# Between the edge part and the node part of a graph network layer: row 0 summed on chip, barriers removed, work moved

## The chip, the cores and the metric

One core of a Trainium2 chip runs the whole program. The metric is the device time of one execution, in microseconds; several executions are timed and the median is given. TensorE (PE) multiplies matrices into PSUM banks, VectorE (DVE), ScalarE (ACT) and GpSimd (POOL) work on tiles, SyncE (SP) issues DMAs. Each engine has its own instruction stream, written out by hand, and waits for others on semaphores.

## The reference, cut to what matters

```python
# x: 10000 x 512, 5000 edges sorted by dst, edge_attr 5000 x 64
def gnn(x, src, dst, edge_attr):             # called with layernorm(x)
    h = mish(concat([x[src], x[dst], edge_attr]) @ W1 + b1)
    messages = mish(h @ W2 + b2)
    agg = segment_sum(messages, dst, 10000)
    u = mish(concat([x, agg]) @ W3 + b3)
    return layernorm(x + u @ W4 + b4) * gamma + beta

def ffn(x):                                  # y0 = x[0]; 9999 RK4 steps, dt = 1/9999
    y0 = x[0]
    f = lambda z: tanh(tanh(z @ W1.T + b1) @ W2.T + b2) @ W3.T + b3
    return all 10000 states of  y' = f(y)  from y0

x = x + gnn(layernorm(x), ...)
x = x + ffn(layernorm(x))
```

The second part needs only row 0 of the first part's result: the layer-normed row 0 starts a differential equation along all 10000 rows, and its states are added to the rows.

## The kernel before, in words

Float32 values are split into a high and a low part, and each large product is three passes on PE. The program has three stretches.

**Edge loop.** Ten blocks of 500 edges (`NE` = 10, `P` = 125 partitions by `S` = 4 tiles). Per block: `layer1` (gathered rows of x and the attributes times W1), `window` (last message part of the block before, transposes of the next block's gathered rows, combine) and `layer2` (times W2). The messages are multiplied by the lower half of W3 already here; `combine` (L1592) multiplies by `same`, a 0/1 matrix that sums the edges of one tile that go to the same node. ACT copies the sums to `zsum` (`sums_out`, L790), and POOL adds them to the rows of a DRAM table `message_sums` by an indirect DMA (`scatter`, L640). Each scatter waits for the one before. DVE makes the row numbers `sum_row_i` (`sum_rows_out`, L1217) only when the scatters of the block before have read the old ones, and then the low parts `zl` (`z_low`, L1224). The table starts out as the bias b3, filled from `b3_bc` by SP (L438).

**Between.** Every engine drains and waits at `edges_over`. Then comes row 0: SP loads its sums `row_agg` from the table, PE turns them to columns (`to_columns`, L1647), the update layers of row 0 follow as small products (L1681 for the second one), DVE makes y0 by two layer norms. The equation is solved in the 32 hidden units (`H`): its right-hand side is a function of a 32-vector along time. `PICARD` = 9 rounds on 16 nodes of time give coefficients `V` (34 x 32). PE expands them to a guess for all 10000 times, 4 groups of 32 partitions by `T` = 2500 times (L1714), into `A_guess`. From the guess 20 stage products (4 stages by `NC` = 5 chunks of `C` = 500 times) make the RK4 slopes, all steps side by side; DVE's scans (`running_sum`, L1378) sum them to `Pex`. The check compares the sums with the guess: products `M_six` times `Pex` (`own_part`, L1734), DVE's subtraction (L1422) and maximum (L1425) per chunk, and a flag that says whether all deviate by less than `TOL`. If not, `If` runs all 10000 steps one after the other. The sums go to the DRAM table `sums_by_time`. Every engine drains and waits at `scan_over`.

**Node loop.** Twenty blocks of 500 nodes, four units `q` each (`nodes(j, b)` on every engine, called by `run_nodes`, L389). A unit n works on several things with fixed lags: statistics of x tile n+6, normalising n+5, transposing n+4 (`turn_tile`, L1772, then `xTh` on ACT and `xTl` on DVE), first update product of n (`update1`, L1776) and its mish on ACT (L997 to L1022) and DVE, second product (`update2`, L1787) of n-5, the FFN's step sums (`steps_lhs`, L1033, L1518) once per block. The loop starts two blocks early, so that the first units hold only the work on x.

The order on an engine is that of the code. One wait on `o_loaded` counts all loads of the between part together, the broadcast of `times` among them:

```python
act.wait_ge(s["o_loaded"], 16 * O_LOADS)                       # L926
dve.wait_ge(s["scattered"], 16 * S * i)                        # sum_rows_out
sp.wait_ge(s["edges_over"], 5)                                 # L489, and so on each engine
```

## Time and profile before

| what | us |
|---|---|
| median of 3 timed runs | 1314.37 (1312.96 to 1316.1) |
| the profiled execution: own time | 1312.93 |
| its span in the profile | 1311.2 |
| PE busy | 1148.2 (88%), 5355 products |
| DVE busy | 792.6 (60%) |
| ACT busy | 852.3 (65%) |
| POOL busy | 617.1 (47%) |

### The profile page before, as it was taken

To read this page: it belongs to the slowest core of one execution; us is meant where nothing else is said; L and a number is where in the kernel's file an instruction comes from. 1 tells how busy PE (TensorE), PEld (TensorE's weight loads), DVE (VectorE), ACT (ScalarE), POOL (GpSimd) and SP (SyncE) were. 2 spreads that over 40 slices of the span, in tenths; PEclk is the share of its full clock that TensorE was granted. 3 is DMA by queue.
4 is the path that set the end of the run, shared out by engine and by line. 5 is a ranking of instruction groups with operands and counts; after the bars stand their busy time and mean duration, and the time that the engine had idled before them with its cause. 6 is when DMAs were issued, how large, how long until landed. Compare 5 with 4: busy or idle time off the path is not lost.

```text
span 1311.2 us, 18876 instructions
## 1 busy us (share of the span) xinstructions
PE 1148.2 (88%) x5355; PEld 915.7 (70%) x5355; DVE 792.6 (60%) x1581; ACT 852.3 (65%) x1374; POOL 617.1 (47%) x756
## 2 busy tenths in 40 slices
PE   0669999999999999965349489999999999999994
PEld 0558888888888888744124168888888888888883
DVE  2557756666566565332226757777777777777754
ACT  1558768677677687442026277787778877787761
POOL 4330532423414411112000146777777877777777
PEclk9779999999999999976558689999999999999998
DMA  6797423323314321411403234556646664666433
GB/s 167 266 323 281 90 57 72 90 43 76 92 32 94 73 52 23 105 25 26 93 1 94 71 104 120 139 172 179 168 131 178 176 170 132 178 168 180 117 101 94
DMA packets 85811, 155.78 MB, mean 119 GB/s; under 512 B 45460, under 2 KB 48730, under 8 KB 77974
## 3 DMA queue, kind: packets, MB, share of 16 engines
q1 hardware_dynamic: 51204, 124.32, 33.2%
q0 software_dynamic: 34560, 30.90, 11.5%
q8 instruction: 21, 0.34, 0.1%
q14 instruction: 26, 0.21, 0.1%
HBM read 102.04 MB, written 52.97 MB: 118 GB/s over the span
## 4 chain that ended last, share of the span: by engine, by line
PE 77%; DMA 8%; ACT 5%; DVE 5%; POOL 3%; issue 2%; SPq 0%; POOLq 0%; DVEq 0%; ACTq 0%
PE bank L1529 31%; PE bank L1571 16%; PE bank L1784 16%; DMA message_sums<-zsum,sum_row_i 5%; PE bank L1533 5%; PE bank L1780 2%; PE bank L1731 1%; PE bank L1826 1%; PE bank L1724 1%; DMA times<-in_time_rule_dram 1%; DMA rows<-in_x_dram,dst_cur 1%; POOL rows L635 1%; POOL yb L727 1%; PE bank L1714 1%; PE bank L1597 1%
## 5 line engine op out<-in xcount | busy, mean ns | idle before, releaser
L645 POOL DMA_INDIRECT message_sums<-zsum,sum_row_i x40 | 80.9, 2023 | 237.2 <-DMA message_sums<-zsum,sum_row_i 174.3
L1571 PE MATMUL bank<-fTh,W1h 128*128 128x500 f32 x360 | 140.8, 391 | 12.2 <-DVE W1l L1054 12.2
L1529 PE MATMUL bank<-W4h,uTh 128*125 128x512 f32 x320 | 131.8, 412 | 0.0
L1784 PE MATMUL bank<-xTh,W3ah 128*128 128x500 f32 x320 | 131.7, 412 | 0.0
L1529 PE MATMUL bank<-W4l,uTh 128*125 128x512 f32 x320 | 126.6, 396 | 0.0
L1529 PE MATMUL bank<-W4h,uTl 128*125 128x512 f32 x320 | 126.4, 395 | 0.0
L1571 PE MATMUL bank<-fTh,W1l 128*128 128x500 f32 x320 | 125.5, 392 | 0.0
L1571 PE MATMUL bank<-fTl,W1h 128*128 128x500 f32 x320 | 125.4, 392 | 0.0
L1784 PE MATMUL bank<-xTh,W3al 128*128 128x500 f32 x320 | 125.3, 392 | 0.0
L1784 PE MATMUL bank<-xTl,W3ah 128*128 128x500 f32 x320 | 124.8, 390 | 0.0
L713 POOL TENSOR_SCALAR var_eps<-mv 125x2 f32<-125x2 f32 (+1 forms) x91 | 17.4, 191 | 216.9 <-DVE mv L1489 133.7
L997 ACT ACTIVATE mish<-bank 128x500 f32<-128x500 f32 x80 | 46.9, 586 | 93.8 <-PE bank L1784 93.8
L732 POOL TENSOR_TENSOR ob<-ob,yb 125x512 f32<-125x512 f32 x80 | 103.2, 1290 | 7.9 <-POOL yb L727 2.0
L1474 DVE TENSOR_TENSOR xTl<-bank,xTh 128x500 fp32r<-128x500 f32 x80 | 54.3, 679 | 85.0 <-ACT xTh L1001 85.0
L727 POOL TENSOR_TENSOR yb<-yb,gamma_bc 125x512 f32<-125x512 f32 x80 | 104.0, 1300 | 0.0
L740 POOL TENSOR_TENSOR xnb<-xraw,b_bc 125x512 f32<-125x512 f32 x80 | 103.5, 1294 | 0.0
L1485 DVE SCALAR_TENSOR_TENSOR u<-mish,bank 128x500 f32<-128x500 f32 x80 | 54.0, 675 | 67.0 <-ACT mish L1010 67.0
L1571 PEld LDWEIGHTS bank<-fTh,W1h 128*128 128x128 f32 x360 | 68.6, 190 | 26.3 <-issue 12.4
L1533 PE MATMUL bank<-ident,rows 125*128 125x125 f32 x320 | 45.3, 291 | 40.7 <-ACT rows L780 35.2
L624 POOL COPY src_cur<-src_all 125x4 int32 (+1 forms) x10 | 1.9, 187 | 159.7 <-PE bank L1533 159.7
L1529 PE MATMUL bank<-W3h,msgh 128*125 128x512 f32 x160 | 67.7, 423 | 9.7 <-DVE msgl L1133 6.8
L1026 ACT ACTIVATE yb<-yb,shift,rstd 125x512 f32<-125x512 f32 x80 | 64.1, 801 | 16.8 <-POOL shift L721 16.8
(256 smaller groups left out, 3211.3 us busy)
## 6 DMA issues: line engine op xcount, KB each, us to landing
message_sums<-b_bc SPq DMA_DIRECT2D x20, 1024.0 KB, 10.8
xraw<-in_x_dram SPq DMA_DIRECT2D x40, 448.0 KB
agg<-message_sums SPq DMA_DIRECT2D x20, 896.0 KB
ob<-in_x_dram SPq DMA_DIRECT2D x20, 896.0 KB
out_dram<-ob SPq DMA_DIRECT2D x20, 896.0 KB
tmp<-in_L_gnn_W_dram SPq DMA_DIRECT2D x4, 1024.0 KB, 6.8
steps_in<-sums_by_time SPq DMA_DIRECT2D x60, 62.5 KB
attr<-in_edge_attr_dram SPq DMA_DIRECT2D x20, 125.0 KB
```

Source lines behind the costliest of these rows:

```text
L645: nc.gpsimd.indirect_dma_start(message_sums[:, :], bass.IndirectOffsetOnAxis(ap=sum_row_i[:, q:q + 1], axis=0), zsum[:, q, :], None, compu ...
L727: nc.gpsimd.tensor_tensor(yb[:, w, :], yb[:, w, :], gamma_bc[:, :], ALU.mult).then_inc(s["yg_done"], 1)
L732: nc.gpsimd.tensor_tensor(ob[:, c, w, :], ob[:, c, w, :], yb[:, w, :], ALU.add).then_inc(s["yx_done"], 1)
L740: nc.gpsimd.tensor_tensor(xnb[:, c, w, :], xraw[:, c, w, :], b4_bc[:, :], ALU.add).then_inc(s["xnb_done"], 1)
L997: nc.scalar.activation(mish[:, k, :], banks[q][:, 0:R], ACT.Exp).then_inc(s["ne_done"], 1)
L1026: nc.scalar.activation(yb[:, w, :], yb[:, w, :], ACT.Identity, bias=shift[:, f, 1:2], scale=rstd[:, f, 1:2]).then_inc(s["yn_done"], 1)
L1474: nc.vector.tensor_tensor(xTl[:, c, :, cols], turned_of(4), xTh[:, c, :, cols].bitcast(f32), ALU.subtract).then_inc(s["xt_lo"], 1)
L1485: nc.vector.scalar_tensor_tensor(u[:, k, :], mish[:, k, :], 1.0, banks[q][:, 0:R], ALU.subtract, ALU.mult, reverse0=True).then_inc(s["u_do ...
L1529: op = nc.tensor.matmul(to, l, r, start=(m == 0), stop=(m == len(passes) - 1))
L1533: op = nc.tensor.transpose(to, of, ident[0:P, 0:P])
L1571: op = nc.tensor.matmul(banks[m][:, 0:R], l, r, start=(n == 0), stop=(n == len(passes) - 1))
L1784: op = nc.tensor.matmul(banks[m][:, 0:R], l, r, start=False, stop=(n == len(passes) - 1))
```

## The change

- **Row 0 on chip.** `same` gets a 126th column, 1 where dst is 0, so row 125 of `zsum` holds a tile's sum for node 0. DVE adds it to row 125 of `b3_bc` after each combine (`row0_add`); PE turns that to columns.
- **No barriers.** `edges_over` and `scan_over` go. SBUF is laid out by offsets, and each reuse waits for what it needs.
- **Last edge block.** The row numbers of the last block have a buffer of their own, `sum_row_last`. The split of the update weights, row 0's layer norm and the products for M and the slope move into the last block's `window` and `layer2`. The sixteen small products of row 0's first update go between `layer2` and `messages` on PE.
- **Loads.** The constants are loaded near the start; `times` isn't loaded any more, `ruleT` is laid out in four groups.
- **First node block.** Its four x tiles are loaded behind `row_steps` 8, their statistics stand in the last edge block, the normalising before y0, and the four transposes in the first four Picard rounds.
- **Packed guess.** `V` is repeated to a 128 x 128 block diagonal matrix, so that a chunk of the guess is one product.
- **Check in the node units.** A chunk is `M_one` times the scaled `Pex` plus `V_minus` times `ruleT` in one bank, and one maximum on DVE. Chunks 0 to 2 stand in unit 2 of block 0, chunks 3 and 4 in unit 3; flag and `If` at the start of block 1.
- **Step sums.** `steps_in` for block j-1 is loaded during block j and copied in its unit 1 (before: block j in unit 3 of block j).

```diff
-            sp.wait_ge(s["layer_up"], 2 * KD * (NE - 1) + KD)
+            sp.wait_ge(s["groups_up"], NT * NE)
             for n in range(2):
                 sp.dma_start(node_staging[:, n, :, :], node_pieces[n][0]).then_inc(...)
-            sp.drain().then_inc(s["edges_over"], 1)
-            sp.wait_ge(s["edges_over"], 5)
-            sp.dma_start(row_agg[:, :], message_sums[0:1, :]).then_inc(s["row_agg_in"], 16)
...
-            for g in range(G):
-                sp.dma_start(times[H * g:H * (g + 1), :], time_rule[KV - 1:KV, g * T:(g + 1) * T].to_broadcast([H, T])
-                             ).then_inc(s["o_loaded"], 16)
+            sp.wait_ge(s["row_steps"], 8)
+            sp.wait_ge(s["n_lo"], 1)
+            for h in range(2):
+                x_load(0, 0, h)
...
-                    if h == 0 and has(j, 0, 0):
-                        if has(j, 0, -S):
-                            sp.wait_ge(s["steps_lo"], j)
-                        steps_load(j)
+                    if h == 0 and has(j, 0, -S):
+                        if has(j, 0, -2 * S):
+                            sp.wait_ge(s["steps_lo"], j - 1)
+                        else:
+                            sp.wait_ge(s["rhs_hi"], 4)
+                        steps_load(j - 1)
...
+            def row0_add(i, q, first=False):
+                if first:
+                    dve.wait_ge(s["table_filled"], 16 * FILLS)
+                dve.wait_ge(s["c_out"], S * i + q + 1)
+                if not first:
+                    wait_apart(dve, s["row0_sum"], S * i + q)
+                nc.vector.tensor_tensor(b3_bc[96:P + 1, :], b3_bc[96:P + 1, :], zsum[96:P + 1, q, :], ALU.add).then_inc(s["row0_sum"], 1)
...
+            nc.vector.tensor_tensor(sum_row_last[:, :], sum_row[:, :], dcol_f[:, :], ALU.add).then_inc(s["sumrow_made"], 1)
+            for h in range(2):
+                dve.wait_ge(s[X_IN[0][h]], 32)
+                for q in (2 * h, 2 * h + 1):
+                    nc.vector.bn_stats(stats[:, q, 0, :], xraw[:, 0, q, :]).then_inc(s["xs_done"], 1)
+            z_low(NE - 1, 0)
...
+            to_columns(b3_bc[96:P + 1, :], ident[96:P + 1, P:P + 1], 2, (s["row_steps"], 9))
...
+                nc.tensor.matmul(banks[1][0:H, 0:G * NQ].rearrange("h (g c) -> h g c", g=G), fW2[0:H, 0:H],
+                                 gq[:, :].unsqueeze(1).to_broadcast([H, G, NQ]), start=True, stop=True).then_inc(s["q_w"], 1)
...
+            for it in range(S):
+                picard(it)
+                if it == 0:
+                    pe.wait_ge(s["y0_wide"], 3)
+                    for k in range(KD):
+                        op = nc.tensor.matmul(banks[6][:, 0:H], y0b3_wide[:, k, :], fW1T[:, k, 0:H], start=(k == 0), stop=(k == KD - 1))
+                    op.then_inc(s["wide_up"], 1)
+                pe.wait_ge(s["xn_done"], it + 1)
+                if it:
+                    pe.wait_ge(s["xt_lo"], it)
+                turn_tile(4, xraw[:, 0, it, :], "xt_up")
...
-                for g in range(G):
-                    at = g * T + c * C
-                    op = nc.tensor.matmul(banks[c % 4][H * g:H * (g + 1), 0:C], V[0:KV, :], ruleT[:, at:at + C],
-                                          start=True, stop=True)
+                nc.tensor.matmul(banks[(5, 6, 7, 3)[c % 4]][:, 0:C], V_guess[:, :], ruleT[:, c * C:(c + 1) * C],
+                                 start=True, stop=True).then_inc(s["ag_up"], 1)
...
+            def deviation(c):
+                if c == 0:
+                    pe.wait_ge(s["pg_made"], 1)
+                if c >= 3:
+                    pe.wait_ge(s["an_max"], c - 2)
+                cols = slice(c * C, (c + 1) * C)
+                nc.tensor.matmul(banks[5 + c % 3][:, 0:C], M_one[:, :], Pex[:, cols], start=True, stop=False)
+                nc.tensor.matmul(banks[5 + c % 3][:, 0:C], V_minus[:, :], ruleT[:, cols], start=False, stop=True).then_inc(s["an_up"], 1)
...
+                        if isinstance(j, int) and j == 0:
+                            for part in ((), (), (0, 1, 2), (3, 4))[q]:
+                                deviation(part)
                         update1(b, q)
+                        if isinstance(j, int) and j == 0 and q == 0:
+                            offsets()
```

The order of the instructions moves in three places. First DVE at the end of the last edge block, where the row numbers, the statistics of x and the low part `zl` of the messages stand. Before:

```order
L1209 TENSOR_REDUCE n_earlier<-same_earlier 125x4 [waits seg]
L1210 TENSOR_SCALAR to_spare<-dcol_f,spare_row 125x4
L1212 TENSOR_SCALAR n_earlier<-n_earlier 125x4 [waits seg]
L1214 TENSOR_TENSOR sum_row<-to_spare,n_earlier 125x4 [waits seg]
L1222 TENSOR_TENSOR sum_row_i<-sum_row,dcol_f 125x4 [waits scattered,seg]
L1226 TENSOR_TENSOR zl<-bank,zh 125x512 [waits z_hi] x4
```

Now:

```order
L1290 TENSOR_SCALAR n_earlier<-n_earlier 125x4 [waits seg]
L1292 TENSOR_TENSOR sum_row<-to_spare,n_earlier 125x4 [waits seg]
L1391 TENSOR_TENSOR sum_row_last<-sum_row,dcol_f 125x4 [waits seg]
L1393 COPY row_cols<-bank 128x4 [waits row_steps]
L1397 BN_STATS stats<-xraw 125x6 [waits x_in]
L1397 BN_STATS stats<-xraw 125x6
L1397 BN_STATS stats<-xraw 125x6 [waits x_in1]
L1397 BN_STATS stats<-xraw 125x6
L1313 TENSOR_TENSOR zl<-bank,zh 125x512 [waits z_hi]
```

The row numbers no longer wait for `scattered`; between them and the first `zl` stand four statistics that wait for the x loads, and the four `zl` no longer follow each other.

Second PE at the end of the last block's second layer (L1529 before, L1670 now, with `h1h` and `W2h`), ahead of the message products (`W3h` and `msgh`). Before:

```order
L1529 MATMUL bank<-h1h,W2h 128x500
L1529 MATMUL bank<-h1l,W2h 128x500
L1529 MATMUL bank<-h1h,W2l 128x500
L1529 MATMUL bank<-W3h,msgh 125x512 [waits c_out,lo_done]
L1529 MATMUL bank<-W3l,msgh 125x512
L1529 MATMUL bank<-W3h,msgl 125x512
```

Now:

```order
L1670 MATMUL bank<-h1l,W2h 128x500
L1670 MATMUL bank<-h1h,W2l 128x500
L1792 MATMUL bank<-fW1T,fW 128x128 [waits o_mats_in]
L1792 MATMUL bank<-fW1T,fW 128x128 x3
L1796 MATMUL bank<-fb,fW1T 128x1 [waits o_consts_in]
L1796 MATMUL bank<-fb,fW1T 128x1 x3
L1802 MATMUL bank<-row_cols,node_staging 128x1 [waits n_staged,row_steps]
L1802 MATMUL bank<-row_cols,node_staging 128x1 x15
L1670 MATMUL bank<-W3h,msgh 125x512 [waits c_out,lo_done]
L1670 MATMUL bank<-W3l,msgh 125x512
```

The products for M (`fW1T`, `fW`), the slope (`fb`) and row 0's first update (`row_cols`) now stand between the two.

Third PE behind the running sums. Before, with the check in one go, then the flag and the branch, and the barrier behind them:

```order
L1736 MATMUL bank<-Pex,M_six 128x500 [waits scan_done] x3
L1744 MATMUL bank<-Pex,groups_before 128x1 [waits scan_done]
L1746 MATMUL bank<-off,M_six 128x1 [waits of_done]
L1736 MATMUL bank<-Pex,M_six 128x500 [waits scan_done,an_dev]
L1751 MATMUL bank<-ident,devtop 1x128 [waits dv_top]
L1753 TENSOR_LOAD flag [waits flag_made]
L1753 ISA x2
L1754 COMPARE_AND_BRANCH
L1755 UNCONDITIONAL_BRANCH
```

Now, in unit 3 of node block 0 (L1674 turns an x tile, L1904 and L1905 are one chunk of the check, L1931 and L1935 are `update1`):

```order
L1674 MATMUL bank<-ident,xraw 128x125 [waits xt_lo,xn_done]
L1674 MATMUL bank<-ident,xraw 128x125 x3
L1904 MATMUL bank<-Pex,M_one 128x500 [waits an_max,st_zs,xt_lo]
L1905 MATMUL bank<-ruleT,V_minus 128x500
L1904 MATMUL bank<-Pex,M_one 128x500 [waits an_max]
L1905 MATMUL bank<-ruleT,V_minus 128x500
L1931 MATMUL bank<-ident,agg 128x125 x4
L1935 MATMUL bank<-xTh,W3ah 128x500
L1935 MATMUL bank<-xTl,W3ah 128x500
```

The products of chunks 3 and 4 stand between the turn of the next tile and the unit's own update and wait for a maximum each (`an_max`); those of chunks 0 to 2 stand likewise in unit 2 and wait for the scaled sums. Flag and branch come only after the fourth update.

## Rows read from the trace of the kernel before

**Rows 1.** Page, busy tenths of TensorE in 40 slices of the span.

```profile
PE   0669999999999999965349489999999999999994
```

**Rows 2.** Windows by stage: busy per engine (instructions), granted clock, DMA share, GB/s.

```profile
642.00:652.00 10.00, 0.28 (x1) 0.00 (x0) 2.90 (x3) 1.15 (x2) 0.00 (x0) 0.62 0.21 45
...
684.00:693.00 9.00, 8.48 (x40) 1.66 (x40) 3.16 (x5) 2.14 (x3) 0.00 (x0) 0.50 0.00 0
...
698.00:726.00 28.00, 28.00 (x66) 12.19 (x65) 20.29 (x34) 20.71 (x34) 0.00 (x0) 0.98 0.27 74
...
744.00:758.00 14.00, 4.30 (x16) 2.83 (x16) 6.74 (x15) 7.21 (x10) 5.55 (x16) 0.50 0.25 74
...
758.00:764.00 6.00, 5.99 (x17) 4.87 (x18) 0.73 (x2) 0.35 (x1) 2.97 (x5) 0.50 0.25 78
...
949.00:956.00 7.00, 7.00 (x36) 5.81 (x35) 4.96 (x10) 5.44 (x9) 5.71 (x8) 1.00 0.00 1
```

**Rows 3.** Chain of waits, 560 to 800: start us, us, what.

```profile
618.55 9.45 DMA message_sums<-zsum,sum_row_i
...
635.61 12.25 DMA times<-in_time_rule_dram
...
764.14 0.59 ACT mish L997
```

**Rows 4.** Timeline of PE, 574 to 666: start, us, work, [idle before <-releaser].

```profile
574.03 0.79 PE L1529 MATMUL bank<-W3h,msgh 128*125 128x512 f32 x1 [6.84 <-DVE msgl L1133]
...
587.37 0.79 PE L1597 MATMUL bank<-zh,same 125*125 125x512 f32 x1 [4.96 <-DVE zl L1226]
...
604.68 6.98 PE L1661 MATMUL bank<-row_cols,node_staging 128*128 128x1 f32 x32 [0.25 <-DVE row_cols L1282]
...
631.08 1.83 PE L1651 MATMUL bank<-one_col,row_agg 1*128 1x1 f32 x8 [19.41 <-DMA row_agg<-message_sums]
...
636.34 5.93 PE L1681 MATMUL bank<-node_staging,row_cols 128*1 128x512 f32 x8
...
662.66 1.87 PE L1693 MATMUL bank<-y0b,fW1T 128*128 128x1 f32 x8 [0.26 <-DVE y0b L1358]
...
665.60 0.26 PE L1703 MATMUL bank<-rule,V 34*32 34x16 f32 x2 [0.56 <-DVE V L1362]
```

**Rows 5.** Timeline of DVE, last edge block and row 0.

```profile
586.55 0.16 DVE L1222 TENSOR_TENSOR sum_row_i<-sum_row,dcol_f 125x4 int32<-125x4 f32 x1 [9.31 <-DMA message_sums<-zsum,sum_row_i]
...
652.59 0.67 DVE L1331 TENSOR_TENSOR row_y<-bank,row_norm_b 1x512 f32<-1x512 f32 x1
```

**Rows 6.** Timeline of PE, guess and first stage products.

```profile
683.92 8.56 PE L1714 MATMUL bank<-ruleT,V 34*32 34x500 f32 x40 [0.27 <-DVE V L1365]
...
693.28 5.37 PE L1731 MATMUL bank<-gst,fW 128*128 128x500 f32 x6 [0.80 <-DVE A_guess L1368]
```

**Rows 7.** Timeline of DVE, last scans and first node statistics.

```profile
729.70 2.62 DVE L1378 TENSOR_TENSOR_SCAN Pex<-zeros,Pex,Ssum 128x500 f32<-128x500 f32 x2
...
744.26 0.69 DVE L1479 BATCH_NORM_STATS2 stats<-xraw 125x6 f32<-125x512 f32 x1 [1.35 <-PEq L1768]
```

**Rows 8.** Timeline of PE, check and first node block.

```profile
735.73 2.03 PE L1736 MATMUL bank<-Pex,M_six 128*128 128x500 f32 x2 [2.33 <-DVE gst L1422]
...
747.57 1.07 PE L1533 MATMUL bank<-ident,xraw 125*128 125x125 f32 x4 [5.15 <-ACT xraw L1015]
...
786.62 0.48 PE L1529 MATMUL bank<-W4h,uTh 128*125 128x512 f32 x1
```

**Rows 9.** Timeline of DVE, one window of an edge block.

```profile
449.60 0.69 DVE L1226 TENSOR_TENSOR zl<-bank,zh 125x512 fp32r<-125x512 f32 x1 [1.98 <-ACT zh L788]
```

**Rows 10.** Timeline of POOL, after the first barrier.

```profile
629.84 0.21 POOL L681 MEMSET blocks<- 128x128 f32 x1 [9.30 <-POOLq L677]
```

**Rows 11.** Timeline of SP, a node block in steady state.

```profile
944.07 1.24 SPq L519 DMA_DIRECT2D steps_in<-sums_by_time  x3
```

**Rows 12.** Timeline of ACT, the same node block.

```profile
951.00 0.59 ACT L997 ACTIVATE mish<-bank 128x500 f32<-128x500 f32 x1 [1.45 <-PE bank L1784]
```

951 lines of the change are left out of this document (537 added, 414 removed).

## Prediction

> **What bounds the kernel now.** I first read the page's forty slices for TensorE [rows 1]: two long stretches at 9 (edge loop, node loop) with a valley between them, slices 18 to 24. The windows by stage show what the valley is: PE idle, or busy at a granted clock of 0.50, which is the 1.2 GHz level, and only in the stages of the time steps at 0.98 [rows 2]. In both loops PE is the bound and the change takes nothing from PE there, so only the valley counts. The chain of waits says what fills it: the last scatter (618.55, 9.45 us), and a load of `times` (635.61, 12.25 us) [rows 3]. Then I followed PE and VectorE through the valley [rows 4 to 8]. All places below are in the time of this profile; the sum is made against its own 1312.93 us, which is 1.4 below the median of 1314.37.
>
> **Part a, tail of the edge loop and row 0.** Before, PE waits 6.84 us for the last message part and starts the products at 574.03; after two tiles it waits 4.96 for `zl`, because VectorE stood 9.31 us for a scatter ahead of one small operation, `sum_row_i` at 586.55 [rows 4, 5]. The last combine follows 13.1 us after the first of 587.37. Then the row chain waits for the last scatter, the barrier and a load: PE sees `row_agg` at 631.08 and is done 1.83 later, at 632.9 [rows 4].
> After, `sum_row_last` needs no scatter, but VectorE waits for the first x block before `zl` instead. That load stands on SP behind the sixteen small products of `row_steps` 8. They took 6.98 us at half clock [rows 4] and now run, with the two products before them, in PE's wait for the messages. I put their end, and the start of the messages, at 575.5 (574 if they all fit; 578.5 if all are slow). For 1 MB of x only a bound is there: from 5 us on, if it is much quicker than `times`, to that load's 12.25 [rows 3]. I take 7.5, as most of it can be read while the last half lands: 583; four `bn_stats` of 0.69 [rows 7] and `zl` give the first combine at 586.4, between 584 and 591. Behind it I take 11.4 instead of 13.1: the third tile's twelve products no longer follow a long idle time, so they run at the rate of the fast clock. Last combine 597.8; copy, row-0 addition and four column products end at 600.4. That is 632.9 to 600.4, **-32.5** (-27 to -36).
>
> **Part b, row 0 to Picard.** Before, 632.9 to 665.60 is 32.7 us. In it the row's product ends at 642.3 (636.34 + 5.93), while VectorE starts on it at 652.59 [rows 4, 5]: 10.3 us stand behind the `times` load, as one wait counts all loads. PE is all but idle there (0.28 of 10 us [rows 2]). `times` is no longer loaded and the other loads are early, so the 10.3 goes. The products for M and slope ahead of the row's product move to part a, about 1.8. What stays is 1.6 of small steps, 5.93, and 13.0 from 652.59 to 665.60: 20.6. **-12.1** (-9 to -15, the product faster if the clock is up).
>
> **Part c, Picard.** Nothing is hidden on PE here: each of nine rounds is a chain through PE, ACT and VectorE. Added are one wide product group like that of 662.66 (1.87) and four tile turns of 1.07 [rows 4, 8], of which I hide 0.1 each in the wait for V. The second product and its tanh have 64 columns instead of 16; I take 0.14 per round, from the 0.26 that PE has for a 16-column one [rows 4], so 1.3. 1.9 + 3.9 + 1.3 = **+7.1** (+3 if turns slip into the waits; +9).
>
> **Part d, guess.** Forty 34x32 products take 8.56 us at clock 0.50 although PE is busy 8.48 of 9 us [rows 2, 6]. Five 128x128 products replace them: at half clock 1.7 each, the same pace (two halves of a stage product are 5.37/3 = 1.8 [rows 6]); at full clock half. Packing V costs one product and three VectorE operations, +1.0. I take the clock to rise during the guess or the first stage products, as it did 5.8 us after the denser stage products began at 693.28 (the 698:726 window has 0.98 [rows 2]): -1.3 on the guess, -2.4 on the stage's first three. **-2.7** (+1.0 if it stays low; -6).
>
> **Part e, from the scans to the node loop.** The last scan ends at 732.3 [rows 7], the first product of the second update layer starts at 786.62 [rows 8]: 54.3 us. The check of five parts, the flag and the barrier took until 744.26 [rows 7], four turns with PE waits of 5.15 and less until 758, at clock 0.50 [rows 2, 8]. All four turns go (they are in part c), and the first update product runs beside the scans. But I don't count the 26 us from 732 to 758 as gain, because new waits take their place. ACT's first unit stands behind the normalising of tile 4, and its statistics behind the last scan on VectorE: 0.7 for each of two, POOL and ACT as before, so ACT starts at 735.5. ACT's unit was (786.62 - 764.14)/5 = 4.5 us [rows 3, 8]; PE has one update, some 3 us, for it and is idle for the rest. Parts 0 to 2 of the check now stand ahead of the third update on PE, two products each. One such product took 1.0 at half clock in each of two halves (735.73 [rows 8]), so 3.4 to 4 a part cold, 1.7 warm: 5 us. Parts 3 and 4 need a free bank, so VectorE's first reduction, which stands behind the third unit's `uTl`: PE idles 5 us, then runs parts 3 and 4 and the fourth update cold, some 10.8. By units: 735.5, 740.5, update to 742.4, 746.8, check to 748, update 751.1, 755.5, check and update to 766.3, 770.7. Then the flag's round trip, 4.4 with the reductions, in which every engine stands in the branch, to 775.1; the fifth update cold to 781.0; first second-layer product at 785.1. **-1.5** (-14 to +9).
>
> **What costs nothing or little.** `row0_add` adds 0.67 us per tile to VectorE in the edge loop, 2.7 a block; one gap in front of `zl` alone is 1.98 us [rows 9], there are four such gaps and others in a block, and PE doesn't wait there. Without that cover it costs 26 us (rival 4). Five memsets of at most 0.21 [rows 10] now precede POOL's gathers at the start: **+0.6** (0 to +1). The 15 small loads put before the first fill wait with it for nothing that PE needs then; I take 0 (-2 to +2). On SP the first sums for the nodes now wait for all scatters, which still end near 628 (618.55 + 9.45 [rows 3]); PE wants those sums some 55 us later, so the scatters are hidden behind row 0, Picard and the stages.
>
> Sum: -32.5 - 12.1 + 7.1 - 2.7 - 1.5 + 0.6 = -41.1, 1271.8 against 1312.93. With half of the distance to the median: **1272 us**. The ends of the parts, which don't all meet, give 1259 to 1284 for this case.
>
> **Rivals.** *1. The ramp is short.* If VectorE's reduction isn't late and PE stays at clock 1.00 through the check, parts 3 and 4 and their update cost 6.5 instead of 10.8, the cold starts (2 each, four of them) go: -13, 1259. For it: PE has more work in the units than before. Against: before, the waits of 4.96 and 5.15 us were followed by products at the half rate (0.79 and 1.07 for what follows them [rows 4, 8]). *2. The clock stays low.* From the row's product to the fifth update each burst is followed by a wait. Before, PE at 744:758 was busy about a third and had clock 0.50, and the first update was slow throughout, 758:764 at 0.50 [rows 2]. If that holds for guess (+3.7) and all updates and check parts (+8): 1284. The Trainium skill, TensorE: Matmul & The Clock Gate, section on how HAM oscillation bites in real kernels, speaks for this one: PE that waits between short bursts drops to the half clock at each wait and pays again each time. By that rule spreading the check over the units is a loss against doing it in one go; the trace agrees for the four turns, at 0.50 with waits of 5.15 and less, and shows nothing for bursts of 5 us. *3. Slower: the step sums come too late.* ACT now copies `steps_in` two units earlier in each block. At 944.07 SP issues the load right behind an x load, and the copy would stand at about 949.5, at the end of the unit before the one of 951.00, where ACT has 1.45 us of idle time [rows 11, 12]. A landing like that of `times`, 12.25 after 945.7, makes ACT wait 8.4 us; four units of 1.45 take 5.8 of it, and 2.6 us times 18 blocks is +47: 1319. It decides from a landing 8.2 us after the need. Against: the DMA engines are idle from 949 to 956 (share 0.00 [rows 2]), so the bytes are there at about 949. *4. VectorE becomes the edge loop's bound:* 40 times 0.67 is +26, 1298. Against: [rows 9]. *5. The change doesn't do what it says:* the wait for x takes the place of the scatter's, and the row comes forward by the barrier and scatters alone; that is the end of part a, +5.5, inside the range.
>
> **How the numbers follow.** Forecast 0.57, rival 1 0.18, rival 2 0.17, rival 4 0.04, rival 3 0.03, rest 0.01. 1253 to 1288 takes in the first three with the bounds of the unknown loads. A difference of 0.2%, 2.6 us, is about what a measurement can tell. Faster 0.96; the same 0.01; slower 0.03 (rival 3).
>
> **What would show it.** Right: the first column product of row 0 some 30 us earlier on PE, Picard's first product some 45 earlier, no wait on a scatter in the last `zl`, and a ramp from the last scan to the first second-layer product still about 50 us long, now with PE waits on ACT and on a reduction. Wrong: a ramp under 42 us (rival 1), clock 0.50 in most of the guess and the units (rival 2), PE waits in each node block behind `steps_lhs` (rival 3), PE gaps in the edge loop behind `zl` (rival 4), or the first `zl` of the last block after 592.

## The result and the profile after

| | us |
|---|---|
| before, beside it | 1313.66 (1312.35 to 1316.1, 4 runs) |
| the changed kernel | 1275.03 (1274.5 to 1276.07, 4 runs) |
| ratio | 0.9708, 95% interval 0.9693 to 0.9722 |
| span, before and after | 1311.2 and 1273.4 |

The forecast of 1272 was 3.0 too low; its range of 1253 to 1288 holds the time. The same kernel, measured again later (below), gave 1270.75. The stages of the two profiles, each from the timeline of PE:

| from | to | before | after | moved | forecast |
|---|---|---|---|---|---|
| start | first `combine` | 134.89 | 138.09 | +3.2 | +0.6 |
| first `combine` | end of row 0's column products | 498.02 | 462.27 | -35.7 | -32.5 |
| end of those | Picard's first product | 32.69 | 21.03 | -11.7 | -12.1 |
| Picard's first product | first guess product | 18.32 | 25.85 | +7.5 | +8.1 |
| guess | running sums done | 48.45 | 43.81 | -4.6 | -3.7 |
| running sums done | first second-layer product | 54.25 | 52.00 | -2.3 | -1.5 |
| first second-layer product | last one | 507.91 | 513.59 | +5.7 | 0 |
| last one | end of the span | 16.67 | 16.76 | +0.1 | 0 |

The eight add to -37.8, which is the difference of the spans. (Forecast +8.1 is 7.1 for the rounds and 1.0 for packing V; -3.7 is the rest of part d.)

The page's forty slices of the kernel after. The valley of [rows 1], slices 18 to 24, is now slices 19 to 23 and less deep.

```profile
PE   0669999999999999997577699999999999999994
```

The timeline of PE after, from the last edge block to Picard; it answers to [rows 4].

```profile
573.51 3.92 PE L1802 MATMUL bank<-row_cols,node_staging 128*128 128x1 f32 x32
...
578.81 0.79 PE L1670 MATMUL bank<-W3h,msgh 128*125 128x512 f32 x1 [1.39 <-DVE msgl L1205]
...
586.68 0.45 PE L1738 MATMUL bank<-zh,same 125*126 125x512 f32 x1
...
599.31 1.05 PE L1782 MATMUL bank<-ident,b_bc 30*128 30x1 f32 x8 [1.41 <-DVE b_bc L1309]
...
602.01 6.35 PE L1818 MATMUL bank<-node_staging,row_cols 128*1 128x512 f32 x8 [1.65 <-DVE row_cols L1437]
...
621.39 0.26 PE L1842 MATMUL bank<-rule,V 34*32 34x16 f32 x2 [0.56 <-DVE V L1484]
...
623.03 1.92 PE L1854 MATMUL bank<-fW1T,y0b_wide 128*128 128x32 f32 x8
624.76 1.07 PE L1674 MATMUL bank<-ident,xraw 125*128 125x125 f32 x4
...
647.24 6.77 PE L1869 MATMUL bank<-ruleT,V_guess 128*128 128x500 f32 x10 [1.06 <-DVE V_guess L1512]
```

The sixteen small products (L1802) fit into the wait for the messages, which is 1.39 us in place of 6.84; the first combine has no wait at all, where 4.96 us stood; the columns of row 0 wait 1.41 us for the last addition, not 19.41 for a load. The timeline of DVE for the same stretch shows the new wait for x. In this profile PE was busy with message products until 586.68, so its first combine did not see that wait; in seven of the other profiles it did (see part a below). `row_y` follows the row's product at once, where [rows 4] and [rows 5] have 10.3 us between them.

```profile
583.42 2.57 DVE L1397 BATCH_NORM_STATS2 stats<-xraw 125x6 f32<-125x512 f32 x4 [2.56 <-DMA xraw<-in_x_dram]
585.90 0.67 DVE L1313 TENSOR_TENSOR zl<-bank,zh 125x512 fp32r<-125x512 f32 x1
...
608.40 0.68 DVE L1451 TENSOR_TENSOR row_y<-bank,row_norm_b 1x512 f32<-1x512 f32 x1 [3.85 <-PE bank L1818]
```

The windows by stage after (columns as in [rows 2]). Picard is at clock 0.50. The guess and the stages' start have 0.69 and the rest of the stages 1.00; the check's units are at 0.86 and 0.83.

```profile
621.00:647.00 26.00, 14.62 (x80) 9.38 (x80) 5.45 (x19) 7.01 (x22) 1.99 (x1) 0.50 0.39 89
647.00:655.00 8.00, 6.90 (x11) 2.90 (x12) 3.48 (x6) 2.13 (x3) 0.00 (x0) 0.69 0.00 0
655.00:682.00 27.00, 27.00 (x65) 12.30 (x66) 17.61 (x31) 20.54 (x33) 0.00 (x0) 1.00 0.00 1
696.00:715.00 19.00, 14.32 (x55) 9.96 (x53) 8.12 (x16) 12.49 (x20) 7.82 (x15) 0.86 0.39 120
715.00:730.00 15.00, 9.36 (x28) 5.44 (x28) 4.64 (x10) 4.94 (x8) 2.51 (x6) 0.83 0.01 3
```

The timeline of PE on the ramp to the node loop; it answers to [rows 8].

```profile
691.05 0.38 PE L1895 MATMUL bank<-Pex,groups_before 128*128 128x1 f32 x2 [3.29 <-DVE Pex L1524]
...
695.49 1.10 PE L1674 MATMUL bank<-ident,xraw 125*128 125x125 f32 x4 [4.06 <-ACT xraw L1087]
...
701.53 1.01 PE L1904 MATMUL bank<-Pex,M_one 128*128 128x500 f32 x2
...
715.79 2.00 PE L1904 MATMUL bank<-Pex,M_one 128*128 128x500 f32 x2 [5.47 <-DVE devmax L1564]
717.59 1.87 PE L1905 MATMUL bank<-ruleT,V_minus 128*128 128x500 f32 x2
719.26 1.49 PE L1904 MATMUL bank<-Pex,M_one 128*128 128x500 f32 x2
720.58 1.00 PE L1905 MATMUL bank<-ruleT,V_minus 128*128 128x500 f32 x2
...
731.31 0.37 PE L1909 MATMUL bank<-ident,devtop 128*1 128x128 f32 x1 [6.16 <-DVE devtop L1569]
733.60 1.06 PE L1931 MATMUL bank<-ident,agg 125*128 125x125 f32 x4 [1.92 <-issue]
...
743.05 0.48 PE L1670 MATMUL bank<-W4h,uTh 128*125 128x512 f32 x1
```

PE has three long waits there: 4.06 for ACT, 5.47 for the first of the maxima of parts 0 to 2, 6.16 for the last maximum. (A part is a chunk of the check.) Behind each, products begin at the half rate (four turns take 1.10 and 1.06; at the full rate 0.59).

The node loop is where the forecast had nothing. First the timelines of SP and of ACT in one node block, then the chain of waits, where the load of the step sums stands thirteen times among the 55 longest pieces:

```profile
851.67 0.27 SPq L546 DMA_DIRECT2D steps_in<-in_time_parts_dram  x1
```

```profile
852.64 0.80 ACT L1098 ACTIVATE yb<-yb,shift,rstd 125x512 f32<-125x512 f32 x1
857.28 1.11 ACT L1105 ACTIVATE steps_lhs<-steps_in 101x500 fp32r<-101x500 f32 x1 [3.84 <-DMA steps_in<-in_time_parts_dram]
```

```profile
851.67 5.59 DMA steps_in<-in_time_parts_dram
...
1119.91 3.93 DMA steps_in<-in_time_parts_dram
1144.79 7.14 DMA steps_in<-in_time_parts_dram
```

PE then waits for what ACT does behind that copy, an x tile to turn:

```profile
862.11 0.65 PE L1674 MATMUL bank<-ident,xraw 125*128 125x125 f32 x4 [0.64 <-ACT xraw L1087]
```

Five such waits, 2.2 us in all, stand in the loop, and none in the kernel before. Counted from the start of the product before each, the transposes of x take 42.2 us in the loop instead of 38.2, so most of the 5.7 us is lost at them.

### The profile page after: what moved, and what is told of

It is laid out like the page before. It is cut to its first block, busy times and chain, and to the rows that moved or that the text cites. A ratio compares the mean times of both kernels' runs of the same rounds, so it can differ in the third digit from the quotient of the medians.

```text
span 1273.4 us, 18873 instructions
## 1 busy us (share of the span) xinstructions
PE 1147.3 (90%) x5343; PEld 914.6 (72%) x5343; DVE 840.0 (66%) x1640; ACT 850.8 (67%) x1376; POOL 641.9 (50%) x743
## 3 DMA queue, kind: packets, MB, share of 16 engines
q0 software_dynamic: 34560, 30.90, 12.1%
## 4 chain that ended last, share of the span: by engine, by line
PE 56%; POOL 11%; issue 8%; DMA 8%; DVE 7%; ACT 7%; SPq 2%; POOLq 0%; DVEq 0%; ACTq 0%
PE bank L1670 22%; PE bank L1712 17%; PE bank L1935 6%; DMA steps_in<-in_time_parts_dram 5%; PE bank L1674 4%; POOL yb L773 3%; POOL xnb L786 2%; POOL rstd L761 2%; SPq L545 1%; PE bank L1888 1%; PE bank L1879 1%; PE bank L1931 1%; POOL ob L778 1%; DMA rows<-in_x_dram,dst_cur 1%; DVE stats L1638 1%
## 5 line engine op out<-in xcount | busy, mean ns | idle before, releaser
L695 POOL DMA_INDIRECT message_sums<-zsum,sum_row_i x36 | 73.6, 2043 | 204.8 <-DMA message_sums<-zsum,sum_row_i 152.5
L1670 PE MATMUL bank<-W4h,uTh 128*125 128x512 f32 x320 | 132.3, 413 | 0.0
L1935 PE MATMUL bank<-xTh,W3ah 128*128 128x500 f32 x320 | 131.9, 412 | 0.0
L1670 PE MATMUL bank<-W4h,uTl 128*125 128x512 f32 x320 | 126.4, 395 | 0.0
L1670 PE MATMUL bank<-W4l,uTh 128*125 128x512 f32 x320 | 126.3, 395 | 0.0
L1935 PE MATMUL bank<-xTh,W3al 128*128 128x500 f32 x320 | 126.0, 394 | 0.0
L1935 PE MATMUL bank<-xTl,W3ah 128*128 128x500 f32 x320 | 125.4, 392 | 0.0
L786 POOL TENSOR_TENSOR xnb<-xraw,b_bc 125x512 f32<-125x512 f32 x80 | 120.1, 1502 | 0.0
L778 POOL TENSOR_TENSOR ob<-ob,yb 125x512 f32<-125x512 f32 x80 | 109.1, 1363 | 7.9 <-POOL yb L773 2.0
L1674 PE MATMUL bank<-ident,rows 125*128 125x125 f32 x320 | 46.3, 296 | 43.9 <-ACT rows L826 38.4
L1674 PEld LDWEIGHTS bank<-ident,rows 125*128 125x128 f32 x320 | 41.3, 155 | 50.1 <-issue 38.9
L1187 DVE SCALAR_TENSOR_TENSOR tmp<-tmp,bank 128x500 f32<-128x500 f32 x40 | 27.0, 675 | 75.7 <-ACT tmp L862 75.7
```

What stands on the lines that cost most here:

```text
L695: nc.gpsimd.indirect_dma_start(message_sums[:, :], bass.IndirectOffsetOnAxis(ap=(sum_row_last if last else sum_row_i)[:, q:q + 1], axis=0) ...
L778: nc.gpsimd.tensor_tensor(ob[:, c, w, :], ob[:, c, w, :], yb[:, w, :], ALU.add).then_inc(s["yx_done"], 1)
L786: nc.gpsimd.tensor_tensor(xnb[:, c, w, :], xraw[:, c, w, :], b4_bc[:, :], ALU.add).then_inc(s["xnb_done"], 1)
L1187: nc.vector.scalar_tensor_tensor(v, r, 1.0, banks[m][:, 0:R], ALU.subtract, ALU.mult, reverse0=True).then_inc(s["m_done"], 1)
L1670: op = nc.tensor.matmul(to, l, r, start=(m == 0), stop=(m == len(passes) - 1))
L1674: op = nc.tensor.transpose(to, of, ident[0:P, 0:P])
```

## The experiments

Theory: the gain is row 0's sum made on chip, with the wait on loads gone; part of it is given back in Picard (transposes, wide second product), in a ramp with three waits, and in node blocks that wait for `steps_in`. The rivals: the gain is the early work and not the sum on chip; the ramp's cost is the clock, not the waits; the loss in the node loop is noise; VectorE binds the edge loop. All of these kernels are the changed one with the edit shown. The kernel before had medians of 1312.5 to 1313.0 beside them. As two measurements of the changed kernel itself differ by 4.3 us (below), a single edit is read from the length of its own stage first, and from the total only where it moves more than that.

**Row 0's columns wait for the scatters again.**

```diff
             pe.wait_ge(s["row0_sum"], S * NE)
+            pe.wait_ge(s["scattered"], 16 * S * NE)
```

> The changed kernel, but PE's column products of row 0 wait for the last scatter of the message sums, as the kernel before did; the sums still come from the chip. Theory: row 0 on chip carries most of the gain. The last scatter lands near 631 in the changed kernel, the column products start at 599.3: everything from there moves by 31 to 32 us, 1306 to 1308 us. Rival: the barriers and the one load of the times were what held row 0 back, and the wait for the scatters would be hidden behind the x block's preparation or taken up by it: below 1295.

Measured: 1305.62 (1303.39 to 1307.42), ratio 0.9941 (0.9926 to 0.9956). The column products, in this kernel's timeline of PE:

```profile
599.81 0.40 PE L1739 MATMUL bank<-zl,same 125*126 125x512 f32 x1
633.46 1.83 PE L1782 MATMUL bank<-ident,b_bc 30*128 30x1 f32 x8 [33.24 <-issue]
```

The columns are 34.2 later than in the changed kernel, and the time is 30.6 above its 1275.03 (34.9 above the 1270.75 of the second measurement). The view names no releaser for the 33.24 us; the wait for the scatters is the only one that was added. Freeing row 0 from the table is the bulk of the gain; with row 0 held back, everything else together is worth 6.9 against this run's before, 1312.51. What the barriers and the load of `times` cost by themselves was not tried.

**Step sums copied one unit later** (ACT and VectorE, the load where it is).

```diff
-                    if q == 1 and has(j, 0, -S):
+                    if q == 2 and has(j, 0, -S):
```

> The changed kernel with the copy of the step sums (ACT) and its low part (DVE) in unit 2 of a block instead of unit 1; the load stays where it is. Theory: the 5.7 us that the node loop took longer than before (first second-layer product to last: 507.9 before, 513.6 changed) are the 44.7 us that ACT waits for this load, as far as its idle time does not take them up. One unit (6.6 us) later the load has landed, ACT does not wait, and the loop is back at 508: 1269.5 us (1268.5 to 1270.5). Rival: the loop is longer for another reason (the SP order, the output stores that now wait for DVE 52.8 us): no change, 1275. Second rival: the product of the first tile now waits for the copy instead: 1275 or more, with PE waits behind steps_lhs.

Measured: 1270.63 (1270.27 to 1272.68), ratio 0.9687 (0.967 to 0.9703). What shows the cause is the trace: the node loop takes 508.97, and ACT's copy finds its data. The timelines of SP and of ACT in this kernel:

```profile
849.59 0.27 SPq L546 DMA_DIRECT2D steps_in<-in_time_parts_dram  x1
860.37 1.10 ACT L1105 ACTIVATE steps_lhs<-steps_in 101x500 fp32r<-101x500 f32 x1
```

In the changed kernel ACT waited for that load in 17 of 20 blocks, 45.4 us in all, and here never. The loss varies between the profiles: ten profiles with the copy in unit 1, two of them of the changed kernel itself, have 510.3 to 515.4 for the loop, and the two with it in unit 2 have 508.97 and 509.04 (before: 507.91). So the wait costs 1.3 to 6.4 from one profile to another, and it goes with the copy's place. It isn't in step with ACT's waiting: in the second measurement of the changed kernel ACT waits 41.4 us over 18 blocks, PE 0.5 for its x tiles, and the loop takes 510.31.

**Maxima of parts 0 to 2 one unit earlier on VectorE.**

```diff
-                    if isinstance(j, int) and j == 0 and q >= 2:
-                        for part in ((0, 1, 2), (3, 4))[q - 2]:
+                    if isinstance(j, int) and j == 0 and q in (1, 3):
+                        for part in ((0, 1, 2), (3, 4))[q // 2]:
```

> The changed kernel with the maxima of check chunks 0 to 2 on DVE at the end of unit 1 of block 0, ahead of unit 2's mish, instead of at the end of unit 2. Theory: PE's 5.47 us wait for a maximum at 715.79 and the half clock behind it (two chunks took 5.6 instead of 3.4 us) come from the place of the maxima in DVE's order. Both go: the ramp from the last scan to the first second-layer product falls from 52.1 to about 44, time 1267 (1265.5 to 1269). Rival: the ramp is ACT's chain of mish, and PE's wait only fills it: the ramp stays at 50 or more, 1273 to 1275. Second rival: without the wait PE still drops to the half clock elsewhere in the ramp: 1270 to 1272.

Measured: 1263.68 (1261.92 to 1268.78), ratio 0.9625 (0.9609 to 0.9641). The ramp is 43.97 instead of 52.00. The 5.47 us wait is gone. The 4.06 us wait ahead of it is left, and so are two behind it:

```profile
726.98 0.37 PE L1909 MATMUL bank<-ident,devtop 128*1 128x128 f32 x1 [6.16 <-DVE devtop L1569]
...
729.15 1.07 PE L1931 MATMUL bank<-ident,agg 125*128 125x125 f32 x4 [1.79 <-issue]
```

A wait of 5.47 was worth 8.0, because the half-rate products behind it went with it: parts 3 and 4 had taken 5.6 (715.79 to 721.42), and here they take 3.4 (713.73 to 717.09). The profiled execution is the slowest of this kernel; its first combine was at 139.34 and x landed late, which the ramp doesn't see.

**All maxima early, the flag inside unit 3.** VectorE takes the maxima of parts 3 and 4 and their top at the start of unit 3, PE turns the top behind the fourth update, and the flag follows in the middle of unit 3, so that the branch at block 1 might find it made.

```diff
+                    if isinstance(j, int) and j == 0 and q == 3:
+                        deviation(3)
+                        deviation(4)
+                        dve.wait_ge(s["an_max"], NC)
+                        nc.vector.tensor_reduce(devtop[:, :], devmax[:, :], AX.X, ALU.max).then_inc(s["dv_steps"], 1)
...
+                        if isinstance(j, int) and j == 0 and q == 3:
+                            pe.wait_ge(s["dv_steps"], 1)
+                            nc.tensor.transpose(banks[7][0:1, 0:128], devtop[:, :], ident[:, :]).then_inc(s["dv_steps"], 1)
```

> The changed kernel with the early maxima as in the second experiment and in addition the maxima of chunks 3 and 4 at the start of unit 3 on DVE, PE's turn of the maxima right behind the fourth update, and the flag made in the middle of unit 3, so that the branch finds it made. Theory: in the second experiment's kernel PE still stands some 6 us for the last maximum, 1.9 for the flag, and runs the fifth update at the half clock. All of it goes: ramp from the last scan to the first second-layer product 36 (35 to 38) against 44 there and 52 in the changed kernel, 8 us less time than the second experiment. Rival: the branch itself, or the table and loads behind it on SP, hold the block back: ramp 41 or more.

Measured: 1259.99 (1258.35 to 1263.18), ratio 0.9593 (0.9577 to 0.9609); ramp 38.54. The window that had 14.32 us of PE work in 19 is now full. Behind it one wait of PE is left, 3.00 us at the branch, and the update behind that runs at the half rate. Ramp and gain fall short of the forecast (36, and 8 us less than the second experiment: it is 3.7 less in time and 5.4 in the ramp). The flag was not made in time: PE's work ended at 717.09, DVE made the flag at 718.65, because its two last steps stand behind a low part `xTl` that waits for ACT, and PE went on 1.3 us after the flag.

```profile
696.00:715.00 19.00, 19.00 (x72) 12.85 (x71) 10.14 (x19) 12.49 (x20) 7.97 (x15) 0.91 0.40 119
```

```profile
717.75 0.68 DVE L1490 TENSOR_TENSOR xTl<-bank,xTh 128x500 fp32r<-128x500 f32 x1 [1.59 <-ACT xTh L1003]
...
718.65 0.14 DVE L1617 TENSOR_SCALAR flag<-devrow 1x1 int32<-1x1 f32 x1
```

```profile
720.10 1.06 PE L1933 MATMUL bank<-ident,agg 125*128 125x125 f32 x4 [3.00 <-issue]
```

**Eight narrow Picard rounds, the last one wide.** Second product and tanh have 16 columns until round 9, whose 64 are needed to pack V.

```diff
-            def picard(it):
+            def picard(it, wide=False):
...
+                else:
+                    nc.tensor.matmul(banks[1][0:H, 0:NQ], fW2[0:H, 0:H], gq[:, :], start=True, stop=True).then_inc(s["q_w"], 1)
```

> The changed kernel with 16 columns instead of 64 in the second product and its tanh in the first eight Picard rounds; only the last round makes the four copies that the packing needs. Theory: of the 7.5 us that Picard and packing took longer, the 64 columns cost 0.17 us a round (2.20 instead of 2.03 in the rounds without a turn): 8 times 0.17 is 1.4, Picard's first product to the guess 24.5 instead of 25.85, time 1.4 less than the changed kernel's. Rival: the columns cost nothing and the rounds are longer through the waits of the unrolled rounds: no change.

Measured: 1271.92 (1270.51 to 1273.34), ratio 0.9688 (0.9669 to 0.9707); Picard to guess 24.17 instead of 25.85. A round without a turn is 2.20 us in the changed kernel and 2.03 here, as it was before:

```profile
636.07 0.26 PE L1846 MATMUL bank<-rule,V 34*32 34x16 f32 x2 [0.36 <-DVE V L1499]
...
638.10 0.26 PE L1846 MATMUL bank<-rule,V 34*32 34x16 f32 x2 [0.36 <-DVE V L1499]
```

**Transposes in the waits for tanh.** One 125x125 transpose, a quarter of a tile's turn, in each of PE's two waits per round, eight rounds, in place of four at a round's end; the wide products of `y0b_wide` spread likewise.

```diff
             def picard(it):
...
+                fill(it, 0)
                 wait_apart(pe, s["q_g"], it + 1)
...
+                fill(it, 1)
                 wait_apart(pe, s["q_h"], it + 1)
```

> The changed kernel with the four tile turns cut into single transposes, one in each of PE's waits for a tanh in rounds 0 to 7, and the wide product group cut into one product each behind rounds 4 to 7. All that the changed kernel does is still done. Theory: the turns and the wide group cost 5.2 us of Picard's 24.2 because they stand where PE holds the next round up; a transpose of 0.27 fits into a wait of 0.45, so the four turns cost nothing and the wide group about 4 times 0.3: Picard's first product to the guess 22 to 23 instead of 25.85, time 3 to 4 less. Rival: at the half clock each transpose delays the next product by its own time, since the wait for the tanh is only as long as the tanh: 25 to 27, no gain or 1 us more.

Measured: 1270.63 (1267.66 to 1271.14), ratio 0.9671 (0.9655 to 0.9687); Picard to guess 22.06. This kernel's timeline of PE, one round:

```profile
621.10 0.26 PE L1860 MATMUL bank<-rule,V 34*32 34x16 f32 x2 [0.56 <-DVE V L1484]
621.29 0.47 PE L1673 MATMUL bank<-ident,xraw 125*128 125x125 f32 x1
621.72 0.42 PE L1863 MATMUL bank<-gq,fW 32*32 32x64 f32 x2
622.06 0.47 PE L1673 MATMUL bank<-ident,xraw 125*128 125x125 f32 x1
622.53 0.28 PE L1867 MATMUL bank<-M_T,hq 32*16 32x32 f32 x2
623.08 0.29 PE L1860 MATMUL bank<-rule,V 34*32 34x16 f32 x2 [0.27 <-DVE V L1495]
```

A single transpose of 0.47 us fits into a wait of 0.35 to 0.49 with almost nothing over: this round, with two of them, takes 1.98, and two others take 2.01. It doesn't hold in all eight rounds. The three that begin a new tile take 2.67 to 2.90, as the transpose first waits 0.42 to 0.65 for DVE's `xTl` of the tile before, and the two left, each with a piece of the wide product, take 2.23.

**The first low part ahead of the four statistics** (last edge block, DVE).

```diff
+            z_low(NE - 1, 0)
             for h in range(2):
                 dve.wait_ge(s[X_IN[0][h]], 32)
...
-            z_low(NE - 1, 0)
```

> The changed kernel with the first low part of the last block's messages on DVE ahead of the four statistics of the x tiles, so that the first combine does not wait for the load of x. Theory: the wait for x (2.6 us of DVE's idle time, then 2.57 of statistics) took the place of the wait for the scatter and holds the first combine back by 1 us or a little more, since the messages themselves are only there at 584.1: first combine to the row's column products unchanged at 12.6, first message product to first combine 6.7 instead of 7.9, time 1 to 1.5 less. Where the load lands late (5 us of idle time in another run) it gives up to 5. Rival: the statistics only move behind and hold the second low part back instead: no change.

Measured: 1274.17 (2 runs), ratio 0.9705 (0.9686 to 0.9725); a miss. From the last block's first combine to row 0's columns it takes 15.57, not 12.63. DVE makes the first `zl` 2.7 us earlier (1.1 of it from the earlier start of this execution), but PE was not waiting for it; PE now waits 2.51 where it waited 1.10, for a copy on ACT, at the next tile. The wait for x is still there and reaches PE by another way: ACT's `shift` needs the means of the statistics, waits 3.55 for them and stands ahead of the copy `zsum`:

```profile
588.26 0.50 PE L1670 MATMUL bank<-W3h,msgh 128*125 128x512 f32 x1 [2.51 <-ACT zsum L841]
```

```profile
586.70 0.30 ACT L967 ACTIVATE shift<-mv,eps_col 125x4 f32<-125x4 f32 x1 [3.55 <-DVE mv L1401]
```

So the experiment moved the wait and did not take it away. In a profile where x lands later still, this order was not tried.

**Memsets behind the first gathers** (the five `o_set` memsets of POOL moved after `gather(0, 1, first=True)`).

> The changed kernel with the five memsets on POOL behind the gathers of the first edge block instead of ahead of them. The edge loop of the changed kernel runs 3.2 us later than before from its first combine on. Theory: the memsets hold the gathers back by 0.75 us, and the gathers then land 1.3 us later still because they meet the broadcast loads of the constants; both go, and what is left is at most 1.2: 1272.5 (1272 to 1273.5), first combine near 136. Rival: only the 0.75 goes, and the rest comes from the order of the loads on SP: 1274.3, first combine at 137.3.

Measured: 1271.26 (1268.31 to 1273.2), ratio 0.968 (0.9664 to 0.9696); first combine at 135.65. POOL's first gather starts 0.74 earlier, at 4.10 instead of 4.84. The earlier start doesn't reach row 0: its columns end at 600.35, as in the changed kernel (600.36). The sixteen small products took 5.27 us here instead of 3.92, x was loaded behind them, and PE stood for the first `zl`:

```profile
585.29 0.50 PE L1737 MATMUL bank<-zh,same 125*126 125x512 f32 x1 [1.46 <-DVE zl L1312]
```

So the lower time isn't shown to come from the memsets; in the profile most of it is the node loop, 512.05 instead of 513.59. Kernels with an unchanged start differ in theirs too; hence the next two.

**Both kernels unchanged, measured again.**

> The kernel before unchanged, a second look at its start: if its early start (first combine at 134.9) belongs to the kernel, it is 134.9 again within 0.5; if the landing of the gathers varies in it too, it is later by 1 us or more.

> The changed kernel unchanged, a second look at its start: if the start is 3.2 us later by the change, the first combine is near 138 again; if the landing of the gathers varies by itself, it is anywhere from 135 to 140 while the POOL engine's first gather stays at 4.8.

Measured: before 1312.62, first combine at 134.90 (134.89 the first time). Changed kernel 1270.75 (1270.67 to 1270.83), ratio 0.9679 (0.9662 to 0.9697), first combine 137.07, node loop 510.31; the two medians of the same kernel differ by 4.3, of which 1.0 is the start and 3.3 the node loop. Over the ten profiles with the changed start the first combine is at 135.63 to 139.34, median 137.3; the two kernels with late memsets have 135.65 and 135.35. So the start is about 2.4 us later by the change, 0.7 of it by the memsets; what delays the gathers' landing beyond that stays open (the chain of waits has 10.66 from their issue in the changed kernel and 9.36 before). That the constant loads, now early, compete with them was not tried.

**Row 0's addition on one column.**

```diff
+                to = D if isinstance(i, int) and i >= NE - 2 else 1
-                nc.vector.tensor_tensor(b3_bc[96:P + 1, :], b3_bc[96:P + 1, :], zsum[96:P + 1, q, :], ALU.add)
+                nc.vector.tensor_tensor(b3_bc[96:P + 1, 0:to], b3_bc[96:P + 1, 0:to], zsum[96:P + 1, q, 0:to], ALU.add)
```

> The changed kernel, with row 0's addition in the first eight edge blocks done for one of its 512 columns (it leaves out the rest of those sums). If VectorE's 0.67 us per tile lies in gaps, nothing changes: 1275 give or take 2, and the edge loop from the first combine to the first combine of the last block stays at 448.6. If it bound the loop (rival 4): up to 32 x 0.6 = 19 us faster.

Measured: 1272.99 (1272.56 to 1273.42), ratio 0.9697 (0.9679 to 0.9714); first combine to first combine of the last block 448.42 instead of 448.59. In the first eight blocks the addition takes 0.15 us there instead of 0.69. The addition is hidden. Rival 4 falls.

**Five edits together** (flag inside unit 3, step sums later, memsets later, narrow rounds, transposes in the tanh waits).

> The changed kernel with five edits together: maxima and flag inside unit 3 (as in e9_flag_early), step sums copied one unit later (e1), memsets behind the first gathers (e3), eight narrow Picard rounds (e5) and transposes in Picard's tanh waits (e6). If each edit works on a stretch of its own, the gains add: from e9's 1260.0 take 3 to 4.5 for the step sums, 4 for the transposes, 1.7 for the narrow rounds, 1 for the memsets: 1249 to 1251, Picard's first product to the guess about 20.5, ramp 38.5, node loop 508 to 509. Rival: the shorter gaps let the clock or ACT's order eat part of it (with the transposes in the tanh waits ACT's copies of the turned tiles sit between tanhs already): 1253 to 1256.

Measured: 1250.54 (1249.68 to 1251.67, 5 runs), ratio 0.9526 (0.9513 to 0.9539): the fastest here, below both kernels, and where the sum of the single gains put it. Picard to guess 20.80, ramp 37.97, node loop 509.04. From the changed kernel's profile to this one Picard gives 5.0, the ramp 14.0 and the node loop 4.6; the earlier start and the last edge block give 0.8 together, for the reason seen with the memsets.

```profile
722.71 0.48 PE L1675 MATMUL bank<-W4h,uTh 128*125 128x512 f32 x1
```

## Why the forecast was right, and where it was off

**Part a** was right in cause and nearly in size, but its end was met by luck. The columns ended at 600.36 where the text had 600.4, by errors that cancel. The start was 3.2 us late instead of 0.6, and the last edge block's window cost another 1.4. Against that the tail itself was 4.6 shorter than forecast: the sixteen products took 3.92 and ended 2.7 earlier in their place, x landed 5.59 us after its issue, and so the first combine was bound by the message products and not by x.

That is the quick one of two forms of this tail. Eleven profiles have its order unchanged up to the last combine. In four of them, both of the changed kernel among them, the sixteen products took 3.79 to 4.01 us at a granted clock of 0.91 to 0.96, and the columns ended 462.0 to 462.4 us behind the first combine. In the other seven the clock fell earlier within the products (0.66 to 0.77 over them), they took 4.70 to 5.39, the load of x was issued later, PE stood 0.72 to 2.85 us for the first `zl`, and the columns ended 464.2 to 467.0 us behind the first combine (the kernel whose columns wait for the scatters left aside). Why the clock falls earlier in some executions is not shown. So x does bind in most of these kernels, as the text had it.

**Part b**, -11.7 against -12.1: `row_y` starts 0.04 us behind the product (602.01 + 6.35) instead of 10.3; this is read from the rows, no experiment isolates it. **Part c with packing**, +7.5 against +8.1: the wide group 1.92 (1.9), a turn 1.07 (1.07), 0.17 per round for the wider second product and tanh (0.14). The experiments show that 5 of these are not needed: transposes slip into the waits, which the text had only as its lower bound. **Part d**, -4.6 against -3.7: the clock rose in the guess, as chosen, and the first three stage products took 2.75 instead of 5.37.

**Part e**, -2.3 against -1.5, and for the reasons given. Counted from the end of the sums, ACT's first unit was forecast at +3.2 and came at +3.6; the check of parts 0 to 2 was done at +15.5 (+15.7); PE then waited 5.47 for the first reduction (5); the flag was through at +42.6 (+42.8); the first second-layer product came at +52.0 (+52.8). Parts 3 and 4 with their update took 8.9, not 10.8, as the clock rose within them. That this wait could be taken out was rival 1, and the two experiments on the ramp did it, by an order that the change doesn't have: 8.0 and 13.5 us of the ramp.

**Rival 2**, the clock that stays low, did not happen: the guess had 0.69 and the units 0.86 and 0.83. PE fell to the half rate behind each long wait, and came back to the full rate 4.8 us into the check's burst (2.00, 1.87, 1.49, 1.00). The Trainium skill, TensorE: Matmul & The Clock Gate, section on how HAM oscillation bites in real kernels, says that each such wait is paid for again. The trace agrees for the three waits of the ramp, and the experiment that removed one shows the price, 8.0 for 5.47 us of waiting. That the clock would stay low between the waits, as rival 2 had it, the trace doesn't bear out.

**What failed** is the cushion in rival 3. The text had the bytes of the step sums there at about 949, 3.6 us behind their last issue at 945.41, and ACT's copy at 949.5, 4.1 behind it. The place of the copy was right: where ACT doesn't wait, one unit later, it comes to the copy 10.8 us behind the last issue (849.59 and 860.37), and a unit is 6.6. The landing was wrong: 3.9 to 7.1 us behind the last issue in the thirteen pieces of the chain. A block's idle DMA engines were taken for all twenty. Once ACT waits, it also comes earlier against the load, 1.8 us behind the last issue (853.44 and 851.67); what shifts the two is not shown. The slack was smaller, too: not four times 1.45, but 1.28, 1.45, 1.44 and 0.52 us in front of L997 in four units of the kernel before (at 944.41, 951.00, 957.58 and 964.26), which is 4.7.

ACT waited 45.4 us over 17 blocks (2.7 each), and PE lost 5.7 in all although 2.7 is below 4.7: it already wants the x tile that ACT copies behind the late sums, before the slack of the later units is used. The rival's mechanism was right at an eighth of its price. It was forecast as either nothing or +47, and that was the mistake: a wait that is near its point of decision costs a part in some blocks.

The sum, -41.1 against -37.8 by spans: 5.7 (node loop), 2.6 (start) and 0.5 (part b and the end) were missed, and 3.2 in part a and 2.3 in parts c to e came on top.

## What to carry to other kernels

When a table in DRAM gives back a value that a late chain needs, summing that one row on chip is worth the whole tail of the table's writes, and the row's addition costs nothing while its engine has gaps. A check that is spread over later units must also have its last step, the reduction and the flag, put ahead of work that doesn't need it, above all of work that waits for another engine; the wait alone is not its price, as the products behind it run at the half rate. A load that is consumed earlier in a loop needs its landing, over many blocks, compared with the new point of need; a quiet stretch of the DMA engines in one block is too little for it. A wait that is taken from one engine's order may come back through another's, as the wait for x did through ACT.

## What was not expected

A 125x125 transpose of 0.47 us at the half rate fits between two dependent 32-wide products with almost no cost, as long as nothing else holds it up. The first combine varied by 3.7 us between kernels with the same start, while the two profiles of the kernel before agree within 0.01 us. The first power on POOL in the ramp took longer than the next one:

```profile
692.34 1.88 POOL L761 TENSOR_TENSOR rstd<-var_eps,minus_half 125x1 f32<-125x1 f32 x1
...
696.18 0.56 POOL L761 TENSOR_TENSOR rstd<-var_eps,minus_half 125x1 f32<-125x1 f32 x1
```

It isn't the long pause ahead of it (67.89 us): in the kernel before, POOL's first power follows a pause of 112.67 us and takes 0.58. Here it lies over VectorE's addition of the offsets, and it ends 0.03 to 0.04 us behind that in all twelve profiles with the change:

```profile
692.67 1.52 DVE L1560 TENSOR_SCALAR Pex<-Pex,off 128x2500 f32<-128x2500 f32 x1
```

In the kernel before, the two are more than 10 us apart. That the power waits for VectorE is read from this coincidence, and no run here moves one of them. The power stands in the chain of the first unit of the ramp.
